# Cross-attention kernel: weighing in front of the fourth score tile, projection over six steps, key parts stored by GpSimd

### Which function is being tuned?

```python
q = hidden_state @ Wq + bq                      # 32 x 100 x 256
k = encoder_hidden_state @ Wk + bk              # 32 x 1444 x 64
v = encoder_hidden_state @ Wv + bv
q = q.reshape(b, l, KVH, GROUPS, HD).transpose(0, 2, 3, 1, 4)
k = k.reshape(b, s, KVH, HD).transpose(0, 2, 1, 3)
v = v.reshape(b, s, KVH, HD).transpose(0, 2, 1, 3)
scores = jnp.einsum('bkgld,bksd->bkgls', q, k) / sqrt(HD)
scores = scores + encoder_attention_mask[:, :, None, :, :]
attn = jax.nn.softmax(scores, axis=-1)
out = jnp.einsum('bkgls,bksd->bkgld', attn, v)
out = out.transpose(0, 3, 1, 2, 4).reshape(b, l, H)
x = out @ Wo + bo + hidden_state
return layernorm(x) * gamma + beta
```

### What was edited?

In a step, the weighing and all that stands beside it come behind the third score tile (k = 2), in front of the fourth. The weighing of a half's last step moves from behind the second tile of the next half's first step to behind the third. The six products of the projection stand one in a step, in steps 6 to 11 of the first half, where there were two in each of steps 1 to 3; the maxima are dealt out anew (two a step in steps 0 to 5, four in steps 6 to 11), and the other small pieces move: maximum 4 to 5 or 4, output rows 5 to 1, channels 7 to 3, output projection 8 to 4. GpSimd splits the keys after its share of the layer norm and of the maxima, and issues the stores of each part itself, behind the operation that makes it; SyncE loads queries and keys separately.

```diff
@@ -915,44 +915,40 @@
         KST01_SET, V1_SET = 6, 10
         V_TILES = [list(range(8)), list(range(8, NS))]
 
-        KV_STEPS, V_STEPS = (1, 2, 3), (9, 10)
-        MAX_STEP, ROWS_STEP, CHANNELS_STEP, PROJECT_STEP = 4, 5, 7, 8
+        KV_STEPS, V_STEPS = (6, 7, 8, 9, 10, 11), (9, 10)
+        MAX_STEP, ROWS_STEP, CHANNELS_STEP, PROJECT_STEP = (5, 4), 1, 3, 4
 
 
         UNIT_HEADS = (0, 2, 1, 3)
 
-        TAIL_STEPS = (5, 8, 11)
+        TAIL_STEPS = ((0, 2, 5), (5, 8, 11))
 
         def maxima_behind(j, s):
 
-            if j == 0 and s in KV_STEPS:
-                return (0, 1, 3)
-            if j == 0 and s % 4:
-                return (0, 3)
+            if j == 0:
+                return (0, 1, 2, 3) if s in KV_STEPS else (0, 1)
             return (0, 1, 3) if s % 2 else (0, 1, 2)
 
         def plan_of_maxima(j):
 
             todo = [[(2 * p + a, t, chunk) for a in range(2) for t in range(TILES) for chunk in range(3)] for p in range(2)]
-            sides = [1 - UNIT_HEADS[k] // 2 for s in range(NS) for k in maxima_behind(j, s)]
-            kv_sides = [1] * (len(todo[1]) - sides.count(1)) + [0] * (len(todo[0]) - sides.count(0))
-            assert len(sides) + len(kv_sides) == STEPA - 3 and len(kv_sides) == (CH * len(KV_STEPS) if j == 0 else 0)
             plan, until = [], []
             for s in range(NS):
-                plan += [todo[1 - UNIT_HEADS[k] // 2].pop(0) for k in maxima_behind(j, s)]
-                if s in TAIL_STEPS:
-                    plan.append((None, TILES, TAIL_STEPS.index(s)))
-                if j == 0 and s in KV_STEPS:
-                    plan += [todo[kv_sides.pop(0)].pop(0) for _ in range(CH)]
+                for k in range(HK):
+                    if k in maxima_behind(j, s):
+                        plan.append(todo[1 - UNIT_HEADS[k] // 2].pop(0))
+                    if k == WEIGH_BEHIND and s in TAIL_STEPS[j]:
+                        plan.append((None, TILES, TAIL_STEPS[j].index(s)))
                 until.append(len(plan))
             return plan, until
 
+        WEIGH_BEHIND = 2
         PLAN_A, UNTIL_A = zip(*[plan_of_maxima(j) for j in range(2)])
         assert all(len(plan) == STEPA for plan in PLAN_A)
 
         def step_after(j, s):
 
-            return UNTIL_A[j][s] + 1
+            return UNTIL_A[j][s]
 
         block = ctx.enter_context(nc.Block())
 
@@ -1003,12 +999,7 @@
                 wait(sp, sem, value)
                 sp.sem_inc(S["turn"], 1)
 
-            def store_keys(b):
-
-                for blk, part in enumerate(K_PART):
-                    sp.dma_start(k_blocks[b, :, blk], kp[:, part, :]).then_inc(S["k_out"], 16)
-
-            def load_stack(b, par, j):
+            def load_queries(b, par, j):
 
                 i = slot(par, j, 0)
                 for p in range(2):
@@ -1021,11 +1012,20 @@
                     for a in range(2):
                         sp.dma_start(qtail[i][to, 2 * p + a, :], rows[a * GQ + GQ - 1, :, :, L - TAIL:L])\
                           .then_inc(S[f"kst_in{i}"], 16)
+
+            def load_keys(b, par, j):
+
+                i = slot(par, j, 0)
                 need(S["k_out"], K_OUT * (b + 1))
                 for p in range(2):
                     to = slice(p * HALF_P, p * HALF_P + BLK)
                     src = k_blocks[b].rearrange("(j a p) k e s -> j p (k e) a s", j=2, a=2, p=2)[j, p]
                     sp.dma_start(kst[i][to, :, 0:S2], src).then_inc(S[f"kst_in{i}"], 16)
+
+            def load_stack(b, par, j):
+
+                load_queries(b, par, j)
+                load_keys(b, par, j)
 
             def load_negmax(m, par, j):
 
@@ -1053,9 +1053,7 @@
                     sp.dma_start(mask3[i][:, n, :], mp_dram[b, :, n * SUB:(n + 1) * SUB, :]).then_inc(S["mask3_in"], 16)
 
             sp.wait_ge(S["dve_set"], KST01_SET)
-            sp.wait_ge(S["kparts_ready"], 1)
             sp.wait_ge(S["pool_set"], MASK_SET)
-            store_keys(0)
             load_stack(0, 0, 0)
             load_stack(0, 0, 1)
             sp.dma_start(mp_dram[:, :, L:3 * SUB, :].rearrange("b k l s -> (b k) (l s)"),
@@ -1063,8 +1061,6 @@
             sp.wait_ge(S["mparts_ready"], 1)
             store_mask(0)
             load_mask3(0, 0)
-            sp.wait_ge(S["kparts_ready"], 2)
-            store_keys(1)
             load_stack(1, 1, 0)
             sp.wait_ge(S["mparts_ready"], 2)
             store_mask(1)
@@ -1078,16 +1074,16 @@
                 load_negmax(2 * b + 1, par, 1)
                 need(S["x3_ready"], b)
                 sp.dma_start(x2b[:, :], x2_dram[b]).then_inc(S["x2_in"], 16)
-                if not is_at(b, B - 1, B - 2):
-                    need(S["kparts_ready"], b + 3)
-                    store_keys(b + 2)
-                    need(S["b_done"], 2 * UNITS * b + UNITS)
-                    load_stack(b + 2, par, 0)
                 if not is_at(b, 0):
                     need(S["y_ready"], b)
                     sp.dma_start(out[b - 1], y_out[:, :]).then_inc(S["out_done"], 16)
+                if not is_at(b, B - 1, B - 2):
+                    need(S["b_done"], 2 * UNITS * b + UNITS)
+                    load_queries(b + 2, par, 0)
                 if not is_at(b, B - 1):
                     load_negmax(2 * b + 2, 1 - par, 0)
+                if not is_at(b, B - 1, B - 2):
+                    load_keys(b + 2, par, 0)
                 if not is_at(b, B - 1, B - 2):
                     need(S["mparts_ready"], b + 3)
                     store_mask(b + 2)
@@ -1118,9 +1114,26 @@
             for i in range(2):
                 nc.gpsimd.memset(mask3[i][:, :, :], 0.0).then_inc(S["pool_set"], 1)
 
+            def store_keys(b, *which):
+
+                for blk, part in enumerate(K_PART):
+                    if part in which:
+                        pool.dma_start(k_blocks[b, :, blk], kp[:, part, :]).then_inc(S["k_out"], 16)
+
             def k_parts(b, par):
+                src, rest = kvt[par][0:KV * HEAD, :], kr[:, :]
                 pool.wait_ge(S["kv_act"], 3 * b + 3)
-                parts(pool, nc.gpsimd, kp, kvt[par][0:KV * HEAD, :], kr[:, :], "kparts", b + 1)
+                nc.gpsimd.tensor_copy(kp[:, 0, :], src).then_inc(S["kparts_high"], 1)
+                pool.wait_ge(S["kparts_high"], b + 1)
+                nc.gpsimd.tensor_tensor(rest, src, kp[:, 0, :], ALU.subtract).then_inc(S["kparts_rest"], 1)
+                store_keys(b, 0)
+                pool.wait_ge(S["kparts_rest"], b + 1)
+                nc.gpsimd.tensor_copy(kp[:, 1, :], rest).then_inc(S["kparts_mid"], 1)
+                pool.wait_ge(S["kparts_mid"], b + 1)
+                nc.gpsimd.tensor_tensor(kp[:, 2, :], rest, kp[:, 1, :], ALU.subtract).then_inc(S["kparts_ready"], 1)
+                store_keys(b, 1)
+                pool.wait_ge(S["kparts_ready"], b + 1)
+                store_keys(b, 2)
 
             def mask_parts(b):
                 pool.wait_ge(S["mask_in"], 16 * b + 16)
@@ -1140,6 +1153,8 @@
 
             pool.wait_ge(S["kv_done"], 3)
             load_ctx(pool, 1)
+            pool.wait_ge(S["kparts_ready"], 1)
+            store_keys(0, 0, 1, 2)
             mask_parts(0)
             pool.wait_ge(S["mparts_ready"], 1)
             load_mask(pool, 1)
@@ -1154,18 +1169,18 @@
 
             def body(b, par):
                 max_parts(2 * b + 1)
+                if not is_at(b, 0):
+                    rsqrt(b - 1)
+                    normalise(b - 1)
                 if not is_at(b, B - 1, B - 2):
-                    keys_stored(b + 1)
                     pool.wait_ge(S["kv_done"], 3 * b + 9)
                     if not is_at(b, B - 3):
                         load_ctx(pool, b + 3)
-                    k_parts(b + 2, par)
-
-                if not is_at(b, 0):
-                    rsqrt(b - 1)
-                    normalise(b - 1)
                 if not is_at(b, B - 1):
                     max_parts(2 * b + 2)
+                if not is_at(b, B - 1, B - 2):
+                    keys_stored(b + 1)
+                    k_parts(b + 2, par)
                 if not is_at(b, B - 1, B - 2):
                     mask_parts(b + 2)
                     pool.wait_ge(S["mparts_ready"], b + 3)
@@ -1360,38 +1375,42 @@
                         scores_a(ahead, step, n + 2, j, (b + par) * (STACK // 2) + STACK, masked, 1 - par)
                     step += 1
 
+                first = j == 0 and is_at(b, 0)
                 for s in range(NS):
                     for k in range(HK):
                         scores_b(i, par, n, s, k, masked)
                         if k in maxima_behind(j, s):
                             step_a()
-                        if s == 0 and k == 1 and not (j == 0 and is_at(b, 0)):
-                            weigh(n - 1, par if j else 1 - par, 1 - j, NS - 1)
-                    if s in TAIL_STEPS:
-                        step_a()
-                    if s >= 1:
-                        if s == 1:
-                            wait(pe, S["o_act"], n)
```

(56 more changed lines are left out.)

### Where does the old version spend its time?

The page is one execution under the profiler, slowest core; times in us unless marked ns, Lnnn a source line. Parts: engine busy times, 40 slices in busy tenths (PEclk is TensorE's granted clock), DMA queues, the critical chain, the costliest instruction groups (busy, mean ns, idle before and its releaser), DMA issues.

```text
span 2924.6 us, 46199 instructions
## 1 busy us (share of the span) xinstructions
PE 2296.2 (79%) x15361; PEld 761.6 (26%) x15361; DVE 2212.5 (76%) x3450; ACT 1615.6 (55%) x3793; POOL 1231.3 (42%) x1055
## 2 busy tenths in 40 slices
PE   3567557675439888888888888888888888888886
PEld 1233233233212222222222222222222222222221
DVE  2798888998458777777777777777777777777780
ACT  1212222122103777677777677777677777677776
POOL 7765554663052433343433343433343433343411
PEclk9777778787656999999999999999999999999998
DMA  5424555354354333333333333333333333343310
GB/s 154 113 74 73 98 99 101 85 86 63 52 122 125 100 111 100 102 115 102 109 112 98 103 116 101 110 111 95 106 116 99 111 112 94 106 117 97 92 41 5
DMA packets 170724, 287.12 MB, mean 98 GB/s; under 512 B 83684, under 2 KB 110294, under 8 KB 168310
## 3 DMA queue, kind: packets, MB, share of 16 engines
q1 hardware_dynamic: 152224, 195.57, 28.2%
q0 software_dynamic: 15840, 84.29, 9.4%
q10 hardware_dynamic: 2422, 4.30, 0.4%
HBM read 200.03 MB, written 84.07 MB: 97 GB/s over the span
## 4 chain that ended last, share of the span: by engine, by line
PE 51%; ACT 13%; issue 4%; DVE 3%; DMA 0%; ACTq 0%; SPq 0%; POOL 0%; POOLq 0%; DVEq 0%
PE ps_o L1309 20%; PE ps_b L1295 15%; ACT probs L1490 12%; PE ps_m L1212 6%; PE ps_a L1247 4%; DVE mx L1527 2%; PE ps_a L1240 2%; PE ps_m L1267 1%; PE ps_m L1279 1%; PE ps_m L1223 1%; PE ps_m L1274 1%; PE ps_m L1259 0%; DVE kst L1511 0%; DMA k_blocks<-kp 0%; ACTq L87 0%
## 5 line engine op out<-in xcount | busy, mean ns | idle before, releaser
L1527 DVE TENSOR_REDUCE mx<-ps_a 128x1 f32<-128x482 f32 (+1 forms) x2496 | 1512.7, 653 | 452.7 <-PE ps_a L1247 443.9
L1490 ACT ACTIVATE probs<-ps_b 128x400 f32<-128x400 f32 (+1 forms) x3072 | 1306.9, 511 | 289.6 <-PE ps_b L1295 286.8
L1295 PE MATMUL ps_b<-qst,kst 51*128 51x400 bf16 x3072 | 778.0, 337 | 232.5 <-ACT probs L1490 214.0
L1247 PE MATMUL ps_a<-kst,qst 48*128 48x482 bf16 (+1 forms) x2304 | 719.7, 377 | 20.6 <-DMA kst<-k_blocks 13.4
L1309 PE MATMUL ps_o<-probs,v 128*9 128x400 f32 x6144 | 660.7, 503 | 0.0
L1295 PEld LDWEIGHTS ps_b<-qst,kst 51*128 51x128 bf16 x3072 | 219.5, 94 | 875.1 <-ACT probs L1490 772.4
L1247 PEld LDWEIGHTS ps_a<-kst,qst 48*128 48x128 bf16 x2304 | 177.7, 94 | 214.0 <-DVE mx L1527 161.9
L984 POOL CAST max<-rowmax 128x13 bf16<-128x13 f32 x64 | 12.7, 198 | 512.9 <-DVE rowmax L1534 512.9
L994 POOL DMA_DIRECT2D ctx_t<-in_ctx_t x31 | 24.5, 791 | 414.5 <-PE ps_m L1212 414.5
L1212 PE MATMUL ps_m<-ctx_t,wkv 128*128 128x482 f32 x360 | 195.2, 624 | 0.0
L1434 ACT ACTIVATE kvt<-ps_m,bkv 128x482 f32<-128x482 f32 (+1 forms) x90 | 59.7, 663 | 217.8 <-PE ps_m L1212 217.8
(11 more groups left out here) (168 smaller groups left out, 2550.6 us busy)
## 6 DMA issues: line engine op xcount, KB each, us to landing
ctx_t<-in_ctx_t POOLq DMA_DIRECT2D x32, 1444.0 KB, 8.3
k_blocks<-kp SPq DMA_DIRECT2D x192, 180.5 KB
kst<-k_blocks SPq DMA_DIRECT2D x128, 270.8 KB
mask<-mp_dram SPq DMA_DIRECT2D x96, 287.7 KB
mp_dram<-mp SPq DMA_DIRECT2D x32, 846.1 KB
vb<-v_dram SPq DMA_DIRECT2D x128, 200.0 KB, 4.8
ctx_t<-in_mask POOLq DMA_DIRECT2D x38, 475.0 KB, 4.5
mask<-in_mask POOLq DMA_DIRECT2D x32, 564.1 KB, 4.9
```

The source lines that it names most:

```text
L1247: mm = nc.tensor.matmul(dst, qst[i][rows, u % 2, t * P:(t + 1) * P], kst[i][rows, u % 2, s0:s0 + n], start=True, stop=not masked, skip_gro ...
L1295: mm = nc.tensor.matmul(dst[:, 0:QC], kst[i][side, u % 2, keys], qst[i][side, u % 2, :], start=True, stop=not masked, skip_group_check=True)
L1490: nc.scalar.activation(probs[s % 2][0:rows, u, :], ps_b[0:rows, (HK * s + k) % RING, 0:QC], ACT.Exp)\
L1527: nc.vector.tensor_reduce(mx[j][:, tile, chunk:chunk + 1], ps_a[:, step % RING, 0:n], AX, ALU.max)\
```

### How fast was the old version?

| what | us |
|---|---|
| time, median of 3 runs | 2940.48 (2939.92 to 2943.87) |
| the profiled execution's own time | 2926.39 |
| its span | 2924.6 |
| TensorE (PE) busy | 2296.2 (79%) |
| VectorE (DVE) busy | 2212.5 (76%) |
| ScalarE (ACT) busy | 1615.6 (55%) |
| GpSimd (POOL) busy | 1231.3 (42%) |
| exponentials (L1490), 3072 of 511 ns each | 1306.9 |
| row maxima (L1527), 2496 of 653 ns each | 1512.7 |
| projection (L1212), 360 products of 624 ns each | 195.2 |

### Did it help?

| | before | changed |
|---|---|---|
| time, median on the same chip, us | 2942.18 (2939.92 to 2946.47, 4 runs) | 2898.47 (2886.65 to 2899.86, 4 runs) |
| the profiled execution, its span, us | 2924.6 | 2884.8 |
| PE busy, us | 2296.2 | 2333.5 |
| DVE busy, us | 2212.5 | 2172.5 |
| POOL busy, us | 1231.3 | 1335.5 |

The account below looks back on a forecast made before the run. The prediction took the ring of three PSUM score buffers to set the attention half's time. Projection 1.8 us plus evictions and seam 0.4 us, times 30 batches, made 65 us: 2940 - 65 = 2875 us, range 2830 to 2912.

Parts of the forecast that it names:

- A plain step is a loop of tile, weighing, tile and exponential, and moving the weighing only turns it: Attention half, ring of three PSUM score buffers: weighing before the fourth tile keeps the same terms; plain step about 2.0 us.
- Six projecting steps of three microseconds save 1.8 us a batch: Projection: three steps, each 2.59 us above a plain one (7.8 us a batch), become six products at 1.0 us, 6.0.
- Spreading the products over more steps is what helps: Projection: over six steps each product adds only its 1.00 us, evictions running while TensorE weighs and projects.
- 0.4 us a batch for hidden evictions of the values and for the two weighings no longer crowded, less a new wait for the output copy: Value evictions and the seam of the halves: estimated gain of 0.4 us a batch, after the new output-copy wait.
- 30 equal batches: Whole loop: the 2.2 us gain was multiplied by 30 batches, making 65 us.
- The estimate of 2.2 us a batch: Total gain claimed for each batch: 1.8 us from the projection plus 0.4 us from evictions and seam.
- Keys could come too late, with several us of room: Late key projection, GpSimd split and stores: 3 us late per batch gives about 2965 us; called unlikely, slower 0.05.

### Why was the prediction right in its direction and too large in its gain?

**The measured outcome and its main cause.** The kernel became 43.7 us faster (2942.2 to 2898.5 us). In the two profiled executions the loop over the batches, from its first score tile to the last copy of the weighed output, shrank from 1998.9 to 1969.6 us, 29.3 us. The main cause is the seam between two halves. Before the change the weighing of a half's second-to-last step and that of its last step stood with only two score tiles between them, and ScalarE ran out of score tiles twice, for 0.57 and 0.37 us. With the kernel before and nothing changed but this one weighing, moved from behind the second to behind the fourth score tile of the next half's first step, the loop took 1973.0 us: 25.9 of the 29.3 us, and 0.63 of the 0.78 us a batch (62.79 to 62.16 us, changed kernel 62.01). The idle time of 0.37 us was gone, and the whole kernel took 2902.2 us against 2929.0 on the same chip. The reverse shows less: with that weighing alone put back behind the second tile in the changed kernel, a batch stayed at 61.99 us. There the weighing ahead of it stands one tile earlier than before the change, so three score tiles still lie between the two. Both were not undone together, so that the seam gives as much inside the changed kernel as it does alone is argued. The other part that is shown is the start: from the first product of the projection to the loop's first score tile 86.5 us instead of 92.5, and 92.1 again when SyncE stored the key parts. In the ten profiles this stretch took 85.3 to 87.8 us where GpSimd stores the parts and 92.1 to 95.0 us where SyncE does, so about 6 us come from the new order of stores and query loads. Together 35 us. What stands before the first product is not touched by the change, yet that product began between 813.6 and 826.9 us in the ten profiles; 5.1 us of the profiled difference lie there. The remainder of the 43.7 us is not assigned to a cause; the interval begins at 38 us.

**A plain step is a loop of tile, weighing, tile and exponential, and moving the weighing only turns it: right in the sum, with one term left out.** With the weighing put back behind the fourth tile, and all else as changed, a batch took 61.85 us against 62.01. But this is a balance: the half without projection became 0.7 us shorter (28.1 to 27.4) and the other 0.5 us longer (33.9 to 34.45). With the projection in pairs and a maxima tile behind each product the balance was another, 62.92 us with the weighing in front and 61.94 behind. The forecast kept every plain step at 2.0 us. A step with a maxima tile in front of the weighing took 2.22 us (the third score tile at 1817.27, the next one at 1819.49), one without it 2.00. That tile waits 0.19 us for VectorE to free one of three buffers, and the weighing stands behind it. Moving that tile moves the wait: with it issued behind the fourth score tile instead, the half without projection fell from 28.1 to 27.1 us, and the half with four maxima tiles a step rose from 33.9 to 34.9 us. More buffers were not tried.

**Six projecting steps of three microseconds save 1.8 us a batch: the mis-sized term.** The products did cost 1.00 us each and the evictions did vanish from ScalarE's idle time (217.8 us to 0.0). But a projecting step took 3.23 us and not 3.0 (five of the six, the first 3.04), by the same wait: the three projecting steps and three plain ones of before, 14.0 and 6.1 us, became six steps of 19.2 us, 0.9 us saved and not 1.8. The half without projection gained no time from this and paid for the wait in six of its steps: it went from 27.5 to 28.1 us although the seam in it had become shorter. So what the projection saves and what the waits cost nearly cancel. With the projection in pairs, a maxima tile behind each product and the weighing last, as in the kernel before, but in the new steps, the batch was 61.94 us: no longer than in the changed kernel.

**Spreading the products over more steps is what helps: wrong as such.** With the products in pairs in three steps and no tile between them a batch took 61.52 us, 0.5 us less than spread over six, since two products in a row need 1.82 us and not 2.0.

**0.4 us a batch for hidden evictions of the values and for the two weighings no longer crowded, less a new wait for the output copy: named, but too small.** The crowding alone was worth 0.63 us a batch in the kernel before. The new wait did come: TensorE's weight loads for the weighing sat idle for the copy 63 times, 18.3 us in all; how much of it lengthened the loop is not shown. The forecast also counted 30 equal batches and left out the last two, where the four last halves, by the copies, took 106.0 instead of 112.0 us, and the start, 6.0 us less. At 0.78 us a batch 30 batches give 23 us, these 12 us make it 35, and the rest of the 43.7 us is the unassigned part above. The estimate of 2.2 us a batch was nearly three times too high. That the total still lay inside the forecast's range of 2830 to 2912 us was luck to that extent: it was saved by terms that the forecast did not have.

**Keys could come too late, with several us of room: did not happen, and the room was there.** In the changed kernel the load of the keys was issued 9.9 us ahead of the next batch's first score tile. With SyncE storing the key parts, behind its transfers of the maxima, the load was issued 12.7 us after the last part was ready instead of 4.9, TensorE waited for it at the ends of batches, up to 6.9 us, and the kernel took 3050 us, 4% above the one before. There the tile came 5.1 to 6.9 us after the load, so the room of the changed kernel is 3 to 5 us, an estimate from these rows, and it is gone with the other order of stores. What GpSimd's storing would give with the early projection was not tried. The Trainium skill, page "DMA: Bandwidth & Descriptors", section "Issuing engines are not separate DMA queues", says that starting transfers from several engines saves only the time to initiate them, usually small beside the transfer. Here that time was not small: six stores took 4.92 us to issue on SyncE, while one that GpSimd issues lands after 3.5 us (median). To this comes the place in SyncE's order, 3.7 us behind transfers of the maxima. The load of the keys comes 7.8 us later, mostly for these two, and a batch takes 4.7 us more; here the measurement decides.

### What carries over to other kernels?

When a loop is bound by a ring of buffers between two engines, look for the places where two long pieces of the producer stand fewer tiles apart than the ring holds: at the seams of loops above all, where a piece is carried over from the loop before. Count a piece's own waits before it is put in front of the critical one; a tile that shares a short ring with another engine brings its wait along. And try a change part by part, in the kernel before as well as in the changed one: two parts that cure the same ill show nothing when only one is taken back.

### What was unexpected of the hardware?

VectorE's split of the first keys took 14.4 us in the kernel before and 9.4 us in the changed one. The first of its four operations took 4.97 us in both. The other three overlapped GpSimd's split of the mask in the first kernel, while GpSimd waits for the keys in the second. Timelines of VectorE before, GpSimd before, and VectorE in the changed kernel:

```profile
839.78 3.04 DVE L986 TENSOR_TENSOR kr<-kvt,kp 64x1444 f32<-64x1444 f32 x1
842.97 3.40 DVE L989 CAST kp<-kr 64x1444 bf16<-64x1444 f32 x1
846.40 2.73 DVE L991 TENSOR_TENSOR kp<-kr,kp 64x1444 bf16<-64x1444 f32 x1
```

```profile
841.39 4.22 POOL L986 TENSOR_TENSOR mr<-mask,mp 100x1444 f32<-100x1444 f32 x1
```

```profile
834.67 1.66 DVE L982 TENSOR_TENSOR kr<-kvt,kp 64x1444 f32<-64x1444 f32 x1
836.47 0.90 DVE L985 CAST kp<-kr 64x1444 bf16<-64x1444 f32 x1
837.41 1.66 DVE L987 TENSOR_TENSOR kp<-kr,kp 64x1444 bf16<-64x1444 f32 x1
```

The same operations are up to 3.8 times as long beside GpSimd's, and GpSimd's own takes 4.22 us there against 2.92 alone. The Trainium skill, page "SBUF — State Buffer", section "SBUF: two separate sides", says that the two engines share one pair of ports which one of them holds for a whole instruction. The trace agrees: VectorE's cast began at 842.97, while GpSimd's operation ran until 845.61, and ended at 846.37, 0.76 us after it, where the cast alone takes 0.90.

In the kernel with SyncE's stores a stall of TensorE was followed by a slower clock. TensorE waited 2.27 us, until 1047.88. From 1048.50 to 1051.00 the granted clock was 0.50, the lower of its two levels (1.2 GHz), where it is 1.00 (2.4 GHz) before and after, and a weighing took 1.55 us instead of 0.86. The first microsecond after each of the six longest waits of this trace, 4.0 to 6.9 us, was at 0.50 too. Stretches of the trace: us, busy us and instructions of PE, PEld, DVE, ACT and POOL, granted clock, DMA share, GB/s:

```profile
1045.00:1048.00 3.00, 0.73 (x8) 0.24 (x6) 1.07 (x2) 0.89 (x3) 0.00 (x0) 1.00 0.73 232
1048.50:1051.00 2.50, 2.50 (x17) 0.56 (x17) 1.69 (x4) 1.10 (x4) 0.81 (x4) 0.50 0.42 148
1052.00:1053.00 1.00, 1.00 (x11) 0.33 (x12) 0.57 (x2) 1.00 (x3) 0.00 (x0) 1.00 0.92 243
```
